# Odd score patterns made ahead of the turn, and an even split of the threshold count between VectorE and ScalarE

## The edit

The rewriting to odd integers moves ahead of the turn: the small product `sc` is made first, and the pass that spreads it does the shift and the or. The turned patterns of half 0 go to bank 4 and are copied to SBUF by VectorE as they are; those of half 1 go to bank 3 and stay there. VectorE counts the 512 columns of half 0 in SBUF, ScalarE the 512 of half 1 in PSUM.

```diff
--- before.py
+++ after.py
@@ -71,7 +71,7 @@
 VGROUPS = ((0, 4), (4, HBLK))
 SHIFTS = [28, 24, 20, 16, 12, 8, 4, 0]
 EXACT = 5
-COUNTED = 576
+COUNTED = S
 SIGNED = B * S - COUNTED
 MASKED = -3.0e38
 NOSLOT = 200.0
@@ -307,6 +307,8 @@
         def keys_bank(g):
             return bank[:, (3, 4, 7, 7)[g], 0:B * SK]
 
+
+        SCORE_BANKS = (4, 3)
 
         def spread_count(e):
             return laid_count(QUADS - 1 - (e + 1) % 2) + 16 * (e // 2 + 1)
@@ -653,18 +655,21 @@
                 dve.tensor_tensor(lg[:, ts], lg[:, ts], small[:, 0, ts, None].broadcast_to([P, TB, E0]), ALU.subtract)\
                     .then_inc(Z["lgsub_ready"], 1)
 
+            def odd(dst, src):
+
+                return dve.tensor_scalar(dst, src.bitcast(I32), 1, 1, ALU.logical_shift_left, ALU.bitwise_or)
+
             def gate_scores(b):
 
                 ts = slice(b * TB, (b + 1) * TB)
                 dve.wait_ge(Z["lgexp_ready"], b + 1)
                 link(dve.tensor_reduce(small[:, 1, ts], lg[:, ts], AX.X, ALU.add))
                 link(dve.reciprocal(small[:, 2, ts], small[:, 1, ts]))
-                dve.tensor_tensor(screp[:, ts],
-                                  lg[:, ts, :, None].broadcast_to([P, TB, E0, P // E0]),
-                                  small[:, 2, ts, None, None].broadcast_to([P, TB, E0, P // E0]), ALU.mult)\
-                    .then_inc(Z["screp_ready"], 1)
                 dve.tensor_tensor(sc[:, ts], lg[:, ts], small[:, 2, ts, None].broadcast_to([P, TB, E0]), ALU.mult)\
                     .then_inc(Z["sc_ready"], 1)
+                dve.wait_ge(Z["sc_ready"], b + 1)
+                odd(screp[:, ts].bitcast(I32), sc[:, ts, :, None].broadcast_to([P, TB, E0, P // E0]))\
+                    .then_inc(Z["screp_ready"], 1)
 
             first_q_lo()
             k_lo(2)
@@ -740,23 +745,17 @@
                     ins = dve.bn_stats(stats[:, (n - 1) % 2, i, :], x1[:, TB + i, :])
             link(ins)
             aggregate(n, twice=True)
-            def odd(dst, src):
-
-                return dve.tensor_scalar(dst, src.bitcast(I32), 1, 1, ALU.logical_shift_left, ALU.bitwise_or)
-
-            def gate_rows(b):
-                dve.wait_ge(Z["srep_psum"], b + 1)
-                odd(srep[:, b * S:(b + 1) * S].bitcast(I32), bank[:, 3 + b, :]).then_inc(Z["srep_ready"], 1)
+            def gate_rows():
+                dve.wait_ge(Z["srep_psum"], 1)
+                dve.tensor_copy(srep[:, 0:S], bank[:, SCORE_BANKS[0], :]).then_inc(Z["srep_ready"], 1)
 
             gate_scores(0)
             gate_shift(1, n)
-            gate_rows(0)
+            gate_rows()
             gate_scores(1)
-            dve.wait_ge(Z["sc_ready"], 2)
             odd(sch[:, :, :], sc[:, :, :]).then_inc(Z["sc_ready"], 1)
-            gate_rows(1)
-
-            dve.wait_ge(Z["srep_ready"], 2)
+
+            dve.wait_ge(Z["srep_ready"], 1)
             for k, shift in enumerate(SHIFTS):
 
                 dve.tensor_scalar(junk[:, 0:COUNTED], srep[:, 0:COUNTED], const("cand0") if k == 0 else cand[:, :].bitcast(F32),
@@ -1124,8 +1123,8 @@
                 if k:
                     act.wait_ge(Z["cand_ready"], k)
                 else:
-                    act.wait_ge(Z["srep_ready"], 2)
-                act.activation(junk[:, COUNTED:], srep[:, COUNTED:], ACT.Sign, scale=-1.0,
+                    act.wait_ge(Z["srep_psum"], 2)
+                act.activation(junk[:, COUNTED:], bank[:, SCORE_BANKS[1], :], ACT.Sign, scale=-1.0,
                                bias=cand[:, :].bitcast(F32) if k else const("cand0"), accum_out=signs[:, :])\
                     .then_inc(Z["signs_ready"], 1)
 
@@ -1625,7 +1624,7 @@
 
                 pe.wait_ge(Z["screp_ready"], b + 1)
                 for i in range(TB):
-                    ins = turn(bank[:, 3 + b, i * P:(i + 1) * P], screp[:, b * TB + i].rearrange("p e j -> p (e j)"))
+                    ins = turn(bank[:, SCORE_BANKS[b], i * P:(i + 1) * P], screp[:, b * TB + i].rearrange("p e j -> p (e j)"))
                 ins.then_inc(Z["srep_psum"], 1)
 
             turned(0)
```

## The program it belongs to

```python
scores = jax.nn.softmax(xf @ gate_w.T, axis=-1)   # 1024 tokens x 8 experts
vals, idx = jax.lax.top_k(scores.T, k)            # k = 128 tokens of each expert
kept_w = vals.T
kept_idx = idx.T
...
xf = xf.at[flat_idx].add(out.reshape(k * n, d))
```

## Where the time went without the edit

| | |
|---|---|
| time, median of 3 runs | 235.39 us (235.15 to 235.62) |
| the profiled execution | 235.27 us, span 233.5 us |
| busy, share of the span | PE 93%, VectorE (DVE) 72%, PEld 66%, ScalarE (ACT) 55%, GpSimd (POOL) 38% |
| chain that ended last, whole span | PE 75%, DVE 14%, ACT 5%, issue 3% |
| line L762 (VectorE's count) in that chain | 3% |
| granted TensorE clock | full speed |

### Its profile

How to read it: one execution, slowest core, us unless ns; L and a number is a source line. 1 busy time by engine, 2 the same in 40 slices (tenths; PEclk the granted TensorE clock), 3 DMA queues, 4 the chain that set the end, 5 groups by cost and what they waited for, 6 DMA issues and landing times.

```text
span 233.5 us, 3693 instructions
## 1 busy us (share of the span) xinstructions
PE 217.6 (93%) x1205; PEld 154.2 (66%) x1210; DVE 167.3 (72%) x424; ACT 129.3 (55%) x268; POOL 89.4 (38%) x134
## 2 busy tenths in 40 slices
PE   8979999999998778999999998998999999999994
PEld 2446544664456244787788966765888888888884
DVE  2689876670468777754341898888888889888875
ACT  2426657669732536752645675975555555546461
POOL 6225999020649800000592303242543355345000
PEclk9999999999999999999999999999999999999999
DMA  6416758300000000583043000000112211300002
GB/s 212 150 38 158 305 121 348 128 0 0 1 3 0 0 0 4 108 179 75 4 133 93 0 0 4 0 0 0 48 45 61 74 47 47 86 7 0 0 3 90
DMA packets 7448, 15.01 MB, mean 64 GB/s; under 512 B 1283, under 2 KB 2659, under 8 KB 7174
## 3 DMA queue, kind: packets, MB, share of 16 engines
q1 hardware_dynamic: 6598, 14.01, 20.7%
q10 hardware_dynamic: 832, 0.78, 1.1%
HBM read 10.78 MB, written 0.52 MB: 48 GB/s over the span
## 4 chain that ended last, share of the span: by engine, by line
PE 75%; DVE 14%; ACT 5%; issue 3%; POOL 1%; DVEq 0%; ACTq 0%; POOLq 0%
PE bank L2050 6%; PE bank L2054 6%; PE bank L2051 6%; PE bank L1422 5%; PE bank L1562 5%; PE bank L1548 5%; PE bank L1503 4%; PE bank L1906 3%; PE bank L1448 3%; PE bank L1893 3%; PE bank L2087 3%; DVE att L762 3%; PE bank L2065 3%; PE bank L2084 3%; PE bank L2085 3%
## 5 line engine op out<-in xcount | busy, mean ns | idle before, releaser
L1349 ACT ACTIVATE arena_d<-bank,bias 128x512 f32<-128x512 f32 x33 | 22.7, 687 | 29.2 <-PE bank L2054 29.2
L953 DVE SCALAR_TENSOR_TENSOR arena_d<-bank,bias,arena_d 128x512 f32<-128x512 f32 x33 | 24.7, 750 | 9.3 <-ACT arena_d L1349 9.3
L615 DVE TENSOR_REDUCE smax<-bank 128x3 f32<-128x462 f32 (+2 forms) x44 | 25.2, 620 | 8.4 <-PE bank L1503 8.3
L1146 ACT ACTIVATE arena_c<-bank 128x512 f32<-128x512 f32 x40 | 22.6, 598 | 10.2 <-PE bank L1562 5.4
L2050 PE MATMUL bank<-arena_b 128*128 128x512 f32 x68 | 27.0, 397 | 0.4 <-DVE arena_d L964 0.4
L2054 PE MATMUL bank<-arena_b 128*128 128x512 f32 x68 | 26.7, 392 | 0.0
L2051 PE MATMUL bank<-arena_b 128*128 128x512 f32 x68 | 26.6, 391 | 0.0
L510 POOL CAST arena_b<-rec 128x512 fp32r<-128x512 f32 x17 | 13.7, 803 | 28.3 <-PE bank L2087 28.2
L964 DVE TENSOR_TENSOR arena_d<-arena_d,bank 128x512 f32<-128x512 f32 x31 | 21.1, 681 | 0.7 <-PE bank L2065 0.3
L392 POOL TENSOR_TENSOR rstd<-vareps,neghalf 128x4 f32<-128x4 f32 x8 | 8.1, 1012 | 32.6 <-DVE vareps L557 24.8
L1365 ACT CAST arena_a<-arena_d 128x512 fp32r<-128x512 f32 x32 | 19.6, 612 | 1.7 <-DVE arena_d L964 1.6
(11 more groups left out here) (265 smaller groups left out, 493.7 us busy)
## 6 DMA issues: line engine op xcount, KB each, us to landing
rec<-in_rec SPq DMA_DIRECT2D x17, 257.0 KB, 2.6
arena_d<-in_fc SPq DMA_DIRECT2D x1, 2048.0 KB, 9.2
fc<-in_fc SPq DMA_DIRECT2D x1, 2048.0 KB, 7.9
arena_c<-arena_c SPq DMA_DIRECT2D x8, 256.0 KB, 3.0
arena_a<-yhi SPq DMA_DIRECT2D x14, 64.0 KB, 2.0
x<-in_x SPq DMA_DIRECT2D x2, 256.0 KB, 4.2
arena_a<-ylo SPq DMA_DIRECT2D x7, 64.0 KB, 2.0
pack<-in_pack ACTq DMA_DIRECT2D x1, 382.0 KB, 5.5
```

The costliest lines, as they stand in the source:

```text
L615: dve.tensor_reduce(dst, src, AX.X, ALU.max).then_inc(Z["max_done"], 1)
L953: dve.scalar_tensor_tensor(to[:, k % 2, :], bank[:, 2 + k % 2, :], bias[:, u % SPLITS, 1:2], sil[:, k % 2, :], ALU.add, ALU.mult).then_inc ...
L1146: act.activation(pT[:, n % RING, :], bank[:, 3 + n % 2, :], ACT.Exp, scale=float(DH) ** -0.5)\
L1349: act.activation(sil[:, k % 2, :], bank[:, k % 2, :], f, bias=bias[:, STEPS[k][0] % SPLITS, 0:1])\
```

## Timing with the edit

The kernel needs nearly the same time, 0.33% less.

The kernel after takes 234.56 us (median; 234.42 to 234.62) against 235.39 us. The ratio is 0.9967, with a 95% interval of 0.9955 to 0.9978: a gain of 0.5 to 1.1 us. The profiled execution took 234.62 us, with a span of 232.7 us against 233.5 us. VectorE's share of the chain fell from 14% to 11%, ScalarE's rose from 5% to 7%; line L1127 (ScalarE's count) is now in that chain with 2%, where VectorE's count had 3%.

The account below looks back on a forecast made before the run. One serial chain through VectorE's score work and the eight search rounds was taken to bound the kernel from 70 to 89 us. Gains of 0.43 and 0.3 us summed to 0.73 us: predicted 234.65 us, range 234.1 to 235.3.

Parts of the forecast that it names:

- its two terms: Score work ahead of the search, 0.43 us gained, and the eight rounds of the threshold search, 0.3 us gained.
- this reaches the end whole: From 70 to 89 us: what follows waits for the slots, so a saving here should reach the end whole.
- The score work ahead of the search: Before the threshold search: one pass leaves the chain, the small product precedes each spread pass; net gain 0.43 us.
- one pass of VectorE less: Half 1, ahead of the search: no rewriting out of PSUM (0.69 us) and no hand-off (about 0.04 us).
- 0.3 us more for the small product: Before each spread pass: about 0.2 us for each half, of which some 0.1 us comes back in half 0.
- stay at 0.7 us: Spread pass ahead of the search: as an integer shift and or, it lasts the same 0.7 us.
- the half speed: Integer passes over a broadcast source: each of two costs 0.69 us more, kernel about 236.0 us; chance of slower 0.08.
- the step that failed: Search rounds: VectorE's count ends last, so 64 columns fewer there gain about 0.04 us a round, 0.3 us over eight.
- 687 ns, as forecast: ScalarE's count in each round: an activation of 512 columns from PSUM takes 687 ns against its present 669 ns.

## Review

### Why the time came out as forecast, and why its terms did not

The prediction gave 234.65 us and a sum of -0.73 us; measured were 234.56 us and a median difference of -0.83 us, of which the two traces place 0.60 us in the changed stretch. The traces' other 0.16 us are there before the changed code is reached. The forecast time is met, but of its two terms one came out smaller and the other did not come at all, and a cause that it did not have gave more than half of the 0.60 us.

**What made the kernel faster.** Two things of about equal size. ScalarE counts half 1 where TensorE left it in PSUM, without VectorE's pass over it: up to the second round that gains 0.33 us net. And in the seventh round VectorE's comparison no longer stands still for 0.38 us: that round fell from 2.25 to 1.89 us. The other rounds lost about 0.1 us. The sum is -0.33 - 0.36 + 0.1 = -0.6 us. From the slots on both kernels take 142.3 us, so this reaches the end whole, as the prediction had it.

**The score work ahead of the search: right in direction, its parts mis-sized, its follow-up missed.** The prediction put it at -0.43 us: one pass of VectorE less (0.73 us with its hand-off), and 0.3 us more for the small product that now stands before each spread pass. ScalarE's count started 0.55 us earlier. The pass was worth 0.72 us, about as forecast: with the patterns made ahead, but half 1 still copied to SBUF and the columns split as before, the search started 5.50 us after the last unchanged step (5.33 in the kernel before), and without that copy ScalarE started at 4.78. The price of the order was 0.17 us, not 0.3. In half 0 it cost nothing: the spread pass was done at 70.95, and the step after it waits for GpSimd's `rstd`, which took 1.01 us and ended at 70.99. The spread pass did not stay at 0.7 us, and the half speed that the prediction named as the way to the other side did not come about: as an integer pass from SBUF to SBUF it took 0.43 us in half 0 and 0.64 us in half 1, where the product of two tensors had taken 0.69 and 0.73. The Trainium skill, VectorE: DVE Perf Modes, section "Mode 2×_2P — use both read ports for one tensor", states that a pass over one tensor in SBUF can use both read ports, and that one over two tensors or out of PSUM cannot; the 0.43 us, beside 0.69 us for the copy of as many elements out of PSUM, agrees; the 0.64 us of half 1 is nearer to the slower passes. Why half 1's pass took longer was not tried; GpSimd was busy beside both, with `rstd` over 4 columns in half 0 and with passes over 128 columns in half 1.

**What the prediction did not follow on: TensorE's queue.** The search starts earlier, but six matmuls of the next stage stand in TensorE's queue ahead of the first round's matmul. The comparison is over at 75.53 and its matmul begins at 75.84, 0.53 us behind the comparison's start, where it was 0.36 us. By the start of the next round 0.22 of the 0.55 us are gone, 0.17 of them in this wait. This is read from the trace; no run moved those matmuls.

**The rounds: the step that failed.** In each of the eight rounds VectorE and ScalarE count their columns and read their accumulators, and one comparison on VectorE takes both. The prediction said that VectorE's count ends a round, because it ended last by the record (77.63 us, the end of its pass, against 77.59 for ScalarE's accumulator; VectorE's accumulator ends some 0.01 us behind its pass), and forecast -0.04 us for each of eight rounds. The rounds that neither this queue nor the stall below touches became 0.018 us longer. VectorE has to pass a wait for ScalarE's semaphore before it issues the comparison, and the comparison starts 0.11 us behind ScalarE's end; VectorE's own end came as little as 0.05 us ahead of it, so no more than that is needed there. The two ends were 0.06 us apart: the earlier one already set the round, or was level with the other. The run with the even split alone, both halves in SBUF, shows it: VectorE had 64 columns fewer, ScalarE 64 more, and each round grew by the 0.05 us that ScalarE's count grew by; the kernel took 235.79 us, against 235.28 for the kernel before on the same chip. With half 1 in PSUM, ScalarE's 512 columns took 687 ns, as forecast, against 669 for 448 columns in SBUF and 721 for 512 there, and the round grew by just the 18 ns. So in the rounds the read from PSUM is what keeps the even split nearly free; it gains nothing.

**What was not foreseen at all: the stall.** In the kernel before, the seventh comparison started 0.49 us behind ScalarE's accumulator, where every other one started 0.11 us behind it; nothing that the profile shows held it up. It was the 192nd of VectorE's instructions in the trace. The change takes one instruction out ahead of it. The 192nd is then one that waits for TensorE in any case, and no stall shows. One idle fill put into the kernel after brought the stall back (234.98 us; 0.9992 of the kernel before, with an interval of 0.9983 to 1.0001: from 0.4 us faster to no difference). The same fill in the kernel before took the stall away (234.78 us against 235.28, an interval of 0.3 to 0.7 us faster) with nothing else changed. The forecast was thus met by luck: its 0.3 us from the rounds were not there, and the stall's 0.38 us stood in their place. Without the stall's move the change is worth about 0.2 us by the traces: 0.60 - 0.38, and 0.22 us in the trace of the run that brought the stall back. By its times that run gives 0.0008 of 235.28 us, which is also 0.2, but its interval reaches to no difference.

### What to carry to other kernels

When two engines feed one comparison, the one that ends last in the record need not be the one that sets it: add to each end the way to the consumer, here 0.11 us from ScalarE against at most 0.05 us from VectorE itself, before sizing a shift of work between them. Before a pass is shortened, look at what its consumers stand behind, in their own queues too: a start 0.55 us earlier was worth 0.33 us. And for gains below half a per cent, look for an "issue" hole in the chain of the kernel before; if one idle instruction moves it, it is no merit or fault of the change that is being judged.

### What the runs showed of the hardware

VectorE stood still for 0.38 us at one fixed place of its stream: in all three kernels in which the seventh comparison was the 192nd instruction of the trace, and in none of the three in which it was the 191st or the 193rd. In the latter three the 192nd is an instruction that waits for another engine in any case, so a stall there would not show. In the view of waits of the kernel before it is the only entry in which VectorE waits for itself (us in total, times, longest):

```profile
DVE okb L767 <- DVE att L762: 0.4, 1, 0.4
```

In each of the six traces one packet of 8 KB of a queue of kind "instruction" starts between 86.0 and 88.1 us: 0.7 to 0.9 us behind the stalled comparison's start where there is a stall, and from 0.1 us ahead of that comparison to 1.1 us behind it where there is none. This hints at the loading of instructions; whose instructions the packet holds, and whether their loading is the cause, was not shown. The Trainium skill, Runtime: NRT & Kernel Launch, section "Instruction fetch mechanics", states that the sequencer loads the next block of instructions while it executes the current one, and that the cost of passing from one block to the next is mostly hidden. If the stall is such a load, it is one that was not hidden, for the chain that waits at this place paid 0.38 us; no run here shows that it is one.
